# A two-layer graph network on one core: two VectorE steps reordered, and product operands moved to kilobyte boundaries in SBUF

**Profile.** The page is one execution under the profiler, slowest core; times in us unless marked ns, Lnnn a source line. Parts: engine busy times, 40 slices in busy tenths (PEclk is TensorE's granted clock), DMA queues, the critical chain, the costliest instruction groups (busy, mean ns, idle before and its releaser), DMA issues.

```text
span 878.1 us, 21032 instructions
## 1 busy us (share of the span) xinstructions
PE 854.7 (97%) x6236; PEld 792.8 (90%) x6236; DVE 757.9 (86%) x2001; ACT 683.2 (78%) x1671; POOL 506.2 (58%) x593
## 2 busy tenths in 40 slices
PE   6799999999999999999999999999999999999996
PEld 6799999999999999999999999999999999999995
DVE  4689899899899889898998998988998988998872
ACT  4587887887887887887787787787787787787773
POOL 3555655655655655655655655655665665665652
PEclk9899999999999999999999999999999999999999
DMA  8153343343343343343343343343343343344101
GB/s 204 32 114 75 90 109 73 91 109 77 88 109 77 93 104 80 89 105 82 92 100 83 95 96 84 93 96 84 95 96 87 92 94 88 92 94 97 44 25 37
DMA packets 245488, 78.19 MB, mean 89 GB/s; under 512 B 202368, under 2 KB 237312, under 8 KB 245376
## 3 DMA queue, kind: packets, MB, share of 16 engines
q1 hardware_dynamic: 244288, 75.81, 36.4%
q10 hardware_dynamic: 1088, 1.05, 0.4%
HBM read 44.04 MB, written 32.77 MB: 87 GB/s over the span
## 4 chain that ended last, share of the span: by engine, by line
DVE 27%; PE 26%; issue 25%; ACT 20%; DVEq 1%; DMA 0%; ACTq 0%; POOL 0%; POOLq 0%
PE bank L950 12%; ACT h L567 6%; PE bank_p L950 5%; PE bank_T L950 5%; ACT y_full L604 5%; DVE x L805 4%; DVE s_lo L659 4%; ACT m_hi L575 4%; DVE hb L794 4%; DVE stats L665 3%; DVE mv L675 3%; DVE adjT_full L722 3%; DVE alpha L738 3%; ACT y__hi L604 2%; ACT p L553 2%
## 5 line engine op out<-in xcount | busy, mean ns | idle before, releaser
L385 POOL TENSOR_TENSOR y__lo<-y_full,y__hi 128x256 fp32r<-128x256 f32 x256 | 183.7, 738 | 161.6 <-ACT y_full L604 161.6
L376 POOL TENSOR_TENSOR rstd<-veps,minus_half 128x2 f32<-128x2 f32 x128 | 89.7, 700 | 195.9 <-DVE veps L682 189.7
L950 PE MATMUL bank_p<-w_p_hi,h0T_hi 128*128 128x258 f32 (+1 forms) x512 | 176.8, 361 | 0.7 <-ACT h0T_hi L502 0.7
L950 PE MATMUL bank_p<-w_p_lo,h0T_hi 128*128 128x258 f32 (+1 forms) x512 | 166.6, 341 | 0.0
L950 PE MATMUL bank_p<-w_p_hi,h0T_lo 128*128 128x258 f32 (+1 forms) x512 | 141.3, 337 | 0.0
L950 PE MATMUL bank<-w_gcn_hi,y__hi 128*128 128x256 f32 x512 | 131.1, 291 | 1.6 <-ACT y__hi L604 1.3
L950 PE MATMUL bank<-w_gcn_lo,y__hi 128*128 128x256 f32 x512 | 125.2, 280 | 0.0
L604 ACT ACTIVATE y__hi<-bank,bias_col 128x256 fp32r<-128x256 f32 x256 | 119.7, 468 | 3.0 <-PE bank L950 3.0
L604 ACT ACTIVATE y_full<-bank,bias_col 128x256 f32<-128x256 f32 x256 | 120.5, 471 | 0.0
L480 ACT ACTIVATE h<-x_in,nshift,rstd 128x256 f32<-128x256 f32 x128 | 70.1, 595 | 52.7 <-DVE nshift L695 52.7
L950 PEld LDWEIGHTS bank_p<-w_p_hi,h0T_hi 128*128 128x128 f32 x512 | 96.9, 189 | 7.2 <-ACT h0T_hi L502 1.1
(11 more groups left out here) (95 smaller groups left out, 2358.0 us busy)
## 6 DMA issues: line engine op xcount, KB each, us to landing
x_in<-in_x SPq DMA_DIRECT2D x64, 256.0 KB, 3.4
x_new<-x_out SPq DMA_DIRECT2D x64, 256.0 KB, 2.6
h_rows<-h SPq DMA_DIRECT2D x61, 256.0 KB, 2.0
h_blocks<-h_rows SPq DMA_DIRECT2D x244, 64.0 KB, 2.5
adj_blocks<-in_adj SPq DMA_DIRECT2D x256, 32.0 KB, 2.0
w_raw<-in_L_gnn_Wk ACTq DMA_DIRECT2D x3, 256.0 KB, 7.2
w_raw<-in_L_gnn_W SPq DMA_DIRECT2D x3, 256.0 KB, 5.9
bk_bc<-in_L_gnn_bk SPq DMA_DIRECT2D x1, 384.0 KB, 6.0
```

The lines of the kernel that those rows point to most:

```text
L376: pool.tensor_tensor(rstd[n][k % 2][:], veps[n][k % 2][:], minus_half[:], ALU.pow)\
L385: pool.tensor_tensor(y[n][1][:, c], y_full[n][:, c], plain(y[n][0][:, c]), ALU.subtract)\
L950: return pe.matmul(dst, stationary, moving, start=start, stop=stop, skip_group_check=True)
```

**Old kernel.**

| | before |
|---|---|
| median of 3 runs | 877.57 us (876.8 to 878.27) |
| profiled execution, its time | 879.86 us |
| its span | 878.1 us |
| granted TensorE clock | 0.996 |
| PE busy | 854.7 us (97%) |
| PE weight loads busy | 792.8 us (90%) |
| VectorE busy | 757.9 us (86%) |
| ScalarE busy | 683.2 us (78%) |
| GpSimd busy | 506.2 us (58%) |
| ended last: VectorE, PE, issue, ScalarE | 27%, 26%, 25%, 20% |

**Task.**

```python
h = relu(layernorm(x))
Xw = h @ Wv + bv
sj, si = Xw @ aw[:d, 0], Xw @ aw[d:, 0]
e = leaky_relu(sj[:, None, :] + si[:, :, None] + ab[0], 0.2)
alpha = adj * exp(e)
t = alpha / (sum(alpha, axis=-1, keepdims=True) + 1e-12)
H, Xk = 0, h
for k in range(3):
    H = H + Xk @ Wk[k] + bk[k]
    Xk = einsum('bij,bjd->bid', t, Xk)
x = x + relu(H)
h = relu(layernorm(x))
h = relu(adj @ (h @ W1) + b1)
h = relu(adj @ (h @ W2) + b2)
out = x + adj @ (h @ W3) + b3
```

**Change tried.** In VectorE's loop the low part of the attention matrix (aT_low) now comes before the finishing sum (finish), and the low part of s3 (s3_low) comes before the moments and the guarded variance of a later pair. The tiles that matmuls read are allocated first, behind a filler tile, so that each starts at a multiple of 1024 bytes in a partition, but for p2 and its weights: their rows are widened from 258 to 288 columns (of which 258 are used, as before), so that rows start at multiples of 128 bytes. A scratch tile is dropped, and x_out takes what was written there. The instructions and their sizes are the same.

```diff
+WIDE = D + P // 4
         ident = sb("ident", [P, P])
+        sb("up_to_a_kilobyte", [P, 3 * P // 4])
...
+        w_gcn = [hilo(f"w_gcn{n}", [P, C, D]) for n in range(K)]
+        w_p01 = hilo("w_p01", [P, C, 2 * D])
+        h0T = slots_hilo(2, "h0T", [P, G, C, P])
+        y1 = slots_hilo(2, "y1_", [P, G, D])
+        m = hilo("m", [P, C, G, P])
+        s2 = sb("s2", [P, G, D])
+        s3 = hilo("s3", [P, G, D])
+        y = [hilo(f"y{n}_", [P, C, G, P]) for n in range(2)]
+        h1 = [sb(f"h1_{n}", [P, G, D]) for n in range(2)]
+        aT = slots_hilo(2, "aT", [P, G, P])
+        adjT_full = [sb(f"adjT_full{n}", [P, G, P]) for n in range(4)]
+        adjT = slots_hilo(4, "adjT", [P, G, P])
+        w_p2 = hilo("w_p2", [P, C, WIDE])
+        p2 = slots_hilo(2, "p2_", [P, G, WIDE])
         w_raw = sb("w_raw", [P, 2 * K, C, D])
         wv_raw = sb("wv_raw", [P, C, D])
-        w_p2 = hilo("w_p2", [P, C, D + 2])
-        w_p01 = hilo("w_p01", [P, C, 2 * D])
-        w_gcn = [hilo(f"w_gcn{n}", [P, C, D]) for n in range(K)]
...
-        p2 = slots_hilo(2, "p2_", [P, G, D + 2])
...
                 if nxt is not None and nxt >= ON_TENSOR:
                     turn_rows(nxt, kn)
+                if a is not None:
+                    aT_low(a, k)
                 if d is not None:
                     finish(d, kd)
-                if a is not None:
-                    aT_low(a, k)
...
                 if b is not None:
                     m_low(b)
+                if c is not None and not tail(i):
+                    s3_low(c)
                 if (n := late_moments(i)) is not None:
                     moments(0, n, n % ROUND, lambda: None)
                     guard_variance(0, n, n % ROUND)
-                if c is not None and not tail(i):
-                    s3_low(c)
...
-                    last = matmul(dst[g], rows(hT[a], g, c), w[b][:, c, :], start, a == LO and c == C - 1)
+                    last = matmul(dst[g], rows(hT[a], g, c), w[b][:, c, 0:cols], start, a == LO and c == C - 1)
...
-                        last = matmul(bank_p2[:, g, 0:D + 2], aT[k % 2][a][:, g, :], p2[k % 2][b][:, g, :],
+                        last = matmul(bank_p2[:, g, 0:D + 2], aT[k % 2][a][:, g, :], p2[k % 2][b][:, g, 0:D + 2],
```

More of the change, by code:

```diff
@@ L68, in gnn_kernel, with slots_hilo @@
         ident = sb("ident", [P, P])
+        sb("up_to_a_kilobyte", [P, 3 * P // 4])
+        def slots_hilo(n, name, shape):
+            return [hilo(f"{name}{s}", shape) for s in range(n)]
+        w_gcn = [hilo(f"w_gcn{n}", [P, C, D]) for n in range(K)]
[12 more added lines that the diff above has]
+        p2 = slots_hilo(2, "p2_", [P, G, WIDE])
         w_raw = sb("w_raw", [P, 2 * K, C, D])
         wv_raw = sb("wv_raw", [P, C, D])
-        w_p2 = hilo("w_p2", [P, C, D + 2])
-        w_p01 = hilo("w_p01", [P, C, 2 * D])
-        w_gcn = [hilo(f"w_gcn{n}", [P, C, D]) for n in range(K)]
         wva = sb("wva", [P, C, 2])
@@ L79, in gnn_kernel @@
         bk_bc = sb("bk_bc", [P, K, D])
-        scratch = sb("scratch", [P, 6, D])
         bva = sb("bva", [P, 2])
@@ L92, in slots @@
             return [sb(f"{name}{s}", shape, dt) for s in range(n)]
-        def slots_hilo(n, name, shape):
-            return [hilo(f"{name}{s}", shape) for s in range(n)]
         x_in = slots(X_SLOTS, "x_in", [P, G, D])
         adj_blocks = slots(4, "adj_blocks", [P, G, P])
-        adjT_full = slots(4, "adjT_full", [P, G, P])
-        adjT = slots_hilo(4, "adjT", [P, G, P])
         x1b = slots(4, "x1b", [P, G, D])
@@ L112, in gnn_kernel @@
         h0T_full = slots(2, "h0T_full", [P, G, C, P])
-        h1 = slots(2, "h1_", [P, G, D])
-        h0T = slots_hilo(2, "h0T", [P, G, C, P])
         uv = slots(2, "uv", [P, G, 2])
@@ L119, in gnn_kernel @@
         alpha = slots(2, "alpha", [P, G, P])
-        aT = slots_hilo(2, "aT", [P, G, P])
         sums = slots(2, "sums", [P, G])
         rinv = slots(2, "rinv", [P, G])
-        p2 = slots_hilo(2, "p2_", [P, G, D + 2])
         y1_full = slots(2, "y1_full", [P, G, D])
-        y1 = slots_hilo(2, "y1_", [P, G, D])
         p0b = slots(2, "p0b", [P, G, D])
@@ L129, in gnn_kernel @@
         x1 = slots(2, "x1_", [P, G, D])
-        m = hilo("m", [P, C, G, P])
-        s2 = sb("s2", [P, G, D])
-        s3 = hilo("s3", [P, G, D])
         y_full = [sb(f"y_full{n}", [P, C, G, P]) for n in range(2)]
-        y = [hilo(f"y{n}_", [P, C, G, P]) for n in range(2)]
         def bank(name):
@@ L832, in dot @@
             def dot(dst, a, b, junk, signal):
-                dve.tensor_tensor_reduce(scratch[:, junk, :], a, b, 1.0, 0.0, ALU.mult, ALU.add, dst)\
+                dve.tensor_tensor_reduce(x_out[junk // G][:, junk % G, :], a, b, 1.0, 0.0, ALU.mult, ALU.add, dst)\
                    .then_inc(signal, 1)
@@ L988, in h_low_ready, with times_weights @@
                     pe.wait_ge(hT_lo, i - ON_TENSOR + 1)
-            def times_weights(hT, rows, w, dst, starts, passes=(False, True)):
+            def times_weights(hT, rows, w, cols, dst, starts, passes=(False, True)):
                 steps = [(g, c, a, b) for low in passes for g in range(G) for c in range(C)
@@ L1003, in p2_product @@
                     h_low_ready(i)
-                    times_weights(h0T[k % 2], graph_first, w_p2, dst, range(G), (True,)).then_inc(p2_done, 1)
+                    times_weights(h0T[k % 2], graph_first, w_p2, D + 2, dst, range(G), (True,)).then_inc(p2_done, 1)
                     return
@@ L1010, in p2_product @@
                     pe.wait_ge(y1_made, i)
-                times_weights(h0T[k % 2], graph_first, w_p2, dst, range(G), (False,))
+                times_weights(h0T[k % 2], graph_first, w_p2, D + 2, dst, range(G), (False,))
             def p01_product(i, k, g, chunks=range(C)):
@@ L1090, in s2_product @@
                 dst = [s2_ps[:, g, :] for g in range(G)]
-                times_weights(y[0], chunk_first, w_gcn[1], dst, (0,), (False,))
+                times_weights(y[0], chunk_first, w_gcn[1], D, dst, (0,), (False,))
                 pe.wait_ge(y_lo[0], C * (i + 1))
-                times_weights(y[0], chunk_first, w_gcn[1], dst, (0,), (True,)).then_inc(s2_done, 1)
+                times_weights(y[0], chunk_first, w_gcn[1], D, dst, (0,), (True,)).then_inc(s2_done, 1)
             def z2_product(i, k):
@@ L1107, in s3_product @@
                 dst = [s3_ps[:, g, :] for g in range(G)]
-                times_weights(y[1], chunk_first, w_gcn[2], dst, (0,), (False,))
+                times_weights(y[1], chunk_first, w_gcn[2], D, dst, (0,), (False,))
                 pe.wait_ge(y_lo[1], C * (i + 1))
-                times_weights(y[1], chunk_first, w_gcn[2], dst, (0,), (True,)).then_inc(s3_done, 1)
+                times_weights(y[1], chunk_first, w_gcn[2], D, dst, (0,), (True,)).then_inc(s3_done, 1)
             def z3_product(i, k):
```

**Effect.** Change in run time: -1.1%.

The changed kernel takes 868.06 us (median of 4 runs, 865.48 to 869.68) against 877.18 us before: a ratio of 0.9892, 95% interval 0.9861 to 0.9923. That is faster by 9 us, where 26 us were forecast.

The account below looks back on a forecast made before the run. TensorE, busy 97% of the span, was taken to bound the loop. The moves' at most 31 us, less 6 us for GpSimd's y_lo, left about 25 us; 2 us for layout gave 851 us, 8 in 10 between 838 and 868.

Parts of the forecast that it names:

- the two waits of TensorE: TensorE's recurring waits for s3's low part, 18.8 us in all, and the attention matrix's low part, 12.2 us; both moves target them.
- the 0.5 us forecast: Per trip on TensorE: 0.3 us from moving s3_low first and 0.2 us from moving aT_low, together at most 31 us.
- The moves then leave about 25 us.: Both VectorE moves: at most 31 us gained, less 6 us taken back for GpSimd's y_lo, leaves about 25 us.
- 0.1 us a trip, 6 us in all: GpSimd's y_lo has 0.3 to 0.4 us slack against 0.5 us taken; the shortfall, shared by two trips, costs this.
- a gain of 2 us: Aligned layout: TensorE's work falls by up to 0.6 us a trip, VectorE and ScalarE allow a fraction, counted as 2 us.
- strongest way to slower: Aligned tiles make reads and writes collide: matmul starts 0.119 to 0.128 us, about 906 us; slower overall given 0.06.
- the next limit: VectorE and ScalarE, nearly gapless between the statistics and the next sum, allow only a fraction of the layout's 0.6 us a trip.

**Why the prediction named the right moves and forecast nearly three times the gain.**

The forecast was 851 us; 868.06 us were measured, against 877.18 us before.

- That the two waits of TensorE would go was right. Their rows fell from 18.8 and 12.2 us to 1.8 and 1.0 us. From start to start of the products they freed 0.59 us a trip, more than the 0.5 us forecast.
- The step that failed is the one on what stays: "The moves then leave about 25 us." It charged 0.1 us a trip, 6 us in all, to GpSimd's low part of y at the product with the second weights, and to nothing else. About 0.39 us a trip was given back: 0.13 us at that product, 0.19 us at the product of y with the third weights, and 0.09 us in m and its product with the first weights, less 0.02 us gained elsewhere.
- The main cause is a loop that the forecast didn't follow: after 0.2 us of gain a trip TensorE has to wait for y's low part at the third weights. The loop goes from TensorE's product with y1 to VectorE (the first block's sum, the statistics and all steps up to the shift, with GpSimd's power of the variance beside them), the second norm on ScalarE and behind it the second layer's y, its low part on GpSimd, and TensorE's product with the third weights, behind which TensorE runs on to the next product with y1. In the trace before, the low part of y ends 8.45 us after the last matmul of the y1 product starts; TensorE uses it 0.26 us later and needs 4.42 us to come round: 13.13 us. In the trace after these are 8.59, 0.05 and 4.28 us, a trip of 12.93 us. The parts of any such round add up to the trip; it is the 0.05 us that shows that TensorE now waits on this one. So 0.21 us of slack is what the trip gained, and the rest cancelled out. TensorE's last part lost the 0.34 us pause for s3's low part, but took 0.20 us more in the low pass with the third weights and in m with the first. The way to y grew by 0.14 us, and that is VectorE's sum x: it took 0.84 us on the mean of steady trips, not 0.69, while GpSimd's low part of y for the second weights now ran 0.29 us into it.
- That this loop holds the trip was shown from both sides. With GpSimd's adjacency step moved behind y's low part, or TensorE's low passes rearranged, the trip stayed at 12.93 us and the pause went to another product. With the adjacency's transpose earlier, so that less covered the power on the way to the norm, the norm started 0.11 us later and the kernel took 875.07 us. With the variance earlier as well, the norm came 0.5 us sooner than in the changed kernel and it took 852.39 us. What holds the trip of that faster kernel (12.72 us) was not followed to its end.
- The two waits were added up in the forecast. They don't add: the low part of s3 moved alone gives 867.83 us, the whole gain, and the low part of the attention matrix moved alone gives 877.42 us, nothing. The first wait lies behind the product with the third weights, on TensorE's way to the next y1 product. The second lies ahead of that product, where TensorE has y to wait for as well: with this wait left in, y's low part was ready 0.27 us before its use, and with it gone 0.05 us.
- The layout was booked as a gain of 2 us. By itself it gave 879.87 us, 1.0016 of the kernel before (1.0003 to 1.0029), and where the loop was shortened it cost 4.2 us (852.39 against 848.16 us). It slowed matmul starts with the first and third convolution weights from 0.113 to 0.120 us, and left most others where they were. The forecast's strongest way to slower, aligned tiles that move matmul starts from 0.119 to 0.128 us, had this kind of effect, from a pace that it read at the second weights alone. Its own terms, 0.9 us lost and 0.4 us gained in each of 64 trips, give about 910 us and not 906.
- VectorE and ScalarE were named as the next limit, as nearly gapless. They are a part of the loop, but by order and not by load: putting two of VectorE's instructions in other places, with no work taken away, gained 16 us (868.06 to 852.39 us).

**What to carry to other kernels.**

When several waits of a nearly full engine are taken away, follow one operand round the whole loop, over all engines and back to the same product, before adding the waits up: the gain ends where the next loop's slack is used up, and a wait beside which another operand comes nearly as late is worth next to nothing. A full engine in the chain of waits can still pause: compare starts of the same product in both traces, because a pause ahead of a matmul can hide inside its record. When a freed pause turns up at another product and the trip stays the same, look for the cause upstream of both.

**What the runs showed of the hardware.**

Where operands lie in SBUF changed the pace of 128x256 matmuls at the same granted clock (0.994 to 0.996): 0.113 us from start to start with the convolution weights at 704 bytes modulo 1024, 0.118 to 0.120 at 640, and 0.120 at 0, with m at 0 in all three. Why is open, and the place is not all that sets the pace: with both moves on the old layout, weights at 704, m's product ran at 0.118 us in 42 of 53 trips and at 0.113 in 11, and in the kernel before at 0.113 in all. Other tiles, such as those of the attention products, kept 0.118 to 0.122 us in every layout.

VectorE's sum x, which reads two tiles in SBUF, took 705 ns on the mean before and 825 ns after, where GpSimd's low part of y overlaps it by 0.29 us (before by nothing). The Trainium skill, SBUF — State Buffer, section "Who interferes with whom", has a VectorE instruction with two SBUF inputs contend with a GpSimd instruction that reads SBUF; the trace agrees, with 0.12 us more. In steady trips of the kernels that differ in this overlap, x grew by the overlap less 0.14 us: by 0.07, 0.15 and 0.21 us where GpSimd's record lay over it for 0.21, 0.29 and 0.35 us.

The tiny veps stands at two places of a trip. At the later one it took 1.26 us on the mean in the kernel before, and ended 0.03 us after GpSimd's bias sum (446.23 to 447.54 us in the trip shown); moved behind s3's low part it took 0.26 us. At the other place it took 0.17 us in both. A duration of a small instruction can hold a wait that no wait row shows.
